# One core, 16 sequences of cross-attention and a quantised MLP: the first sequence is prepared in another order, GpSimd's last K split and the branch on the exactness flag move to later points, and SyncE's queue spreads the shift rows

## The edit

The first batch's preparation is reordered: VectorE takes K out of PSUM itself with two fused operations a chunk (copy with maximum, bfloat16 copy with minimum), so the separate range reductions `k_range` go; GpSimd splits K's second and third ranges; ScalarE helps with Q's halves and sends the first shift on its own queue; TensorE runs V's last two steps behind the flag, and 20 more 128x128 matmuls on ones stand between the preparation and the first unit. The constant rows of `k_rows` (`pad_rows`) are loaded as one half per buffer, ones and zeros together; the one for the second buffer comes after the MLP weights. In batch 0 the first two K chunks of batch 1 move from units 1 and 5 to units 5 and 9. In every batch GpSimd's last K split waits for the flag (`flag_ready`) where it waited for `xq_t_ready`, the branch on the flag moves from unit 33 to unit 39, behind that unit's values, VectorE's half of it and `split_shift` move behind the first half of the MLP's hidden rounding, and the shift is written and spread by SyncE's queue behind K's last range where GpSimd's did it. On VectorE `take_wo` goes ahead of `x_normal`.

```diff
+MAXIMUM_AT = STAGE_AT["v2"] - 2
+FIRST_AT = {**STAGE_AT, "k0": 5, "k1": 9}
+KEEP_WARM = 20
@@ sync
+            def load_pads(par):
+                sp.dma_start(k_rows[HEAD_ROWS:HALF, par, :, :], pad_rows[0:HALF - HEAD_ROWS, par]).then_inc(pads_in[par], DMA)
+                sp.dma_start(k_rows[HALF + HEAD_ROWS:HALF + ROWS, par, :, :], pad_rows[0:2, par]).then_inc(pads_in[par], DMA)
@@ spread(n, par)
                 write_k(n, len(SPLITS) - 1)
                 spread_k(n, par, len(SPLITS) - 1)
+                spread_shift(n, par)
+
+            def spread_shift(n, par):
+                sp.wait_ge(shift_ready, n + 1)
+                sp.dma_start(s_scratch.rearrange("t h q -> h t q"), shift_parts[:, :, :]).then_inc(shift_written, DMA)
+                sp.wait_ge(shift_written, DMA * n)
+                for a in range(2):
+                    row = HALF * a + HEAD_ROWS
+                    src = s_scratch.rearrange("t (p a) q -> a t p q", a=2)[a]
+                    sp.dma_start(q_rows[row:row + 2, par, :, :], src).then_inc(shift_spread, DMA)
...
-            for row in (HEAD_ROWS, HEAD_ROWS + 1, HALF + HEAD_ROWS, HALF + HEAD_ROWS + 1):
-                sp.dma_start(k_rows[row:row + 1, :, :, :], pad_rows[0:1]).then_inc(ones_in, DMA)
-            sp.dma_start(q_rows[HEAD_ROWS:HALF, :, :, :], pad_rows[1:, :, :, 0:SQ]).then_inc(q_pads_in, DMA)
+            load_pads(0)
+            sp.dma_start(q_rows[HEAD_ROWS:HALF, :, :, :], pad_rows[2:, :, :, 0:SQ]).then_inc(q_pads_in, DMA)
             write_k(0, 0)
+            spread_k(0, 0, 0)
             write_q(0)
-            spread_k(0, 0, 0)
+            write_k(0, 1)
             spread_q(0, 0)
-            write_k(0, 1)
             write_k(0, 2)
+            load(1)
             spread_k(0, 0, 1)
-            load(1)
             spread_k(0, 0, 2)
             sp.dma_start(w_raw[:, :, :], mlp_w).then_inc(mlp_w_in, DMA)
-            sp.dma_start(k_rows[ROWS:HALF, :, :, :], pad_rows[1:1 + HALF - ROWS]).then_inc(zeros_in, DMA)
+            load_pads(1)
@@ gpsimd
-            pool.wait_ge(q_pads_in, DMA)
-            spread_shift(0, 0)
+            split_k(0, 1)
+            pool.wait_ge(flag_ready, 1)
+            split_k(0, 2)
             def iteration(b, par, mlp, prep):
                 if prep:
                     inverse_root(b + 1, var_ready, var_eps, rstd, rstd_ready)
                     split_k(b + 1, 0)
+                    split_k(b + 1, 1)
                 if mlp:
                     inverse_root(b - 1, var2_ready, var_eps2, rstd2, rstd2_ready)
                 if prep:
-                    split_k(b + 1, 1)
-                if mlp:
-                    pool.wait_ge(xq_t_ready, b)
-                if prep:
+                    pool.wait_ge(flag_ready, b + 2)
                     split_k(b + 1, 2)
-                    spread_shift(b + 1, 1 - par)
@@ scalar: ahead of the first unit
+            halve(k_rest_ready, k_parts[:, MID, SPLITS[0]], k_rest[:, SPLITS[0]], k_halved)
+            halve(q_taken, q_parts[:, TOP, :], q32[:, :], q_topped)
+            halve(q_rest_ready, q_parts[:, MID, :], q_rest[:, :], q_halved)
+            act.wait_ge(v_ones_set, 1)
+            copy_v(0)
+            copy_v(1)
+            first_shift()
+            copy_v(2)
+            copy_v(3)
+            spread_first_shift()
@@ tensor: prepare
-                for i in range(len(CHUNKS)):
-                    make_k(n, i, None)
+                make_k(n, 0, None)
+                make_k(n, 1, None)
                 turn_x(n, stage_use("before", "x"))
+                make_k(n, 2, None)
+                make_k(n, 3, None)
                 make_q(n, stage_use("before", "q"))
-                for i in range(len(V_STEPS)):
-                    make_v(n, i, None)
+                make_v(n, 0, None)
+                make_v(n, 1, None)
                 make_bound(n, stage_use("before", "bound"))
                 make_flag(n, stage_use("before", "flag"))
+                make_v(n, 2, None)
+                make_v(n, 3, None)
                 exact_maximum(n, par, len(PREP_ORDER))
@@ tensor: iteration
-                    if prep and u == STAGE_AT["flag"]:
-                        exact_maximum(n, 1 - par, stage_use(b, "flag") + 1)
+                    if prep and u == MAXIMUM_AT:
+                        exact_maximum(n, 1 - par, stage_use(b, "v2"))
@@ tensor: behind prepare(0, 0)
+            for i in range(KEEP_WARM):
+                pe.matmul(stage[:, 0:P], ones[:, :], ones[:, :], start=True, stop=True)
@@ vector: prepare
                 x_moments(n)
-                split_k(0)
                 x_normal(n)
+                take_first_k(0)
+                split_first_k()
+                take_first_k(1)
+                split_first_k_again()
+                take_x(n)
+                take_first_k(2)
                 dve.wait_ge(consts_in, DMA)
-                x_bias(par)
-                split_k_again(0)
-                split_k(1)
+                take_first_k(3)
+                take_first_q()
...
-                split_k(2)
-                split_k_again(1)
-                take_x(n)
-                split_k_again(2)
-                take_q(n)
-                for i in range(len(CHUNKS)):
-                    k_range(i)
+                split_first_q()
+                x_bias(par)
+                split_first_q_again()
                 reach_of_q(n)
@@ vector: iteration
                     take_o(f)
-                else:
-                    skip(2)
+                    take_wo(f, other)
+                else:
+                    skip(3)
                 if prep:
                     x_normal(n)
-                if mlp:
-                    take_wo(f, other)
...
                     take_flag(n)
-                    exact_maximum(n, other)
...
                     take_v(n, other, 1)
-                    split_shift(n)
...
                 if prep:
+                    exact_maximum(n, other)
+                    split_shift(n)
                     take_v(n, other, 2)
```

More of the change, by code:

```diff
@@ L246, in build @@
         shift_spread = sem("shift_spread")
+        first_shift_written = sem("first_shift_written")
+        first_shift_spread = sem("first_shift_spread")
         out_stored = sem("out_stored")
         kv_w_in = sem("kv_w_in")
-        ones_in = sem("ones_in")
-        zeros_in = sem("zeros_in")
+        pads_in = [sem(f"pads_in{i}") for i in range(2)]
         q_pads_in = sem("q_pads_in")
@@ L292, in build @@
         k_split = sem("k_split")
+        first_split = sem("first_split")
         k_copied = sem("k_copied")
@@ L295, in build @@
         k_halved = sem("k_halved")
+        q_taken = sem("q_taken")
+        q_topped = sem("q_topped")
+        q_rest_ready = sem("q_rest_ready")
+        q_halved = sem("q_halved")
         v_ready = sem("v_ready")
@@ L343, in load_first @@
                 sp.dma_start(y_t[0:DC, cols], ctx_t[0][:, cols]).then_inc(y_first[i], DMA)
+            def load_pads(par):
+                sp.dma_start(k_rows[HEAD_ROWS:HALF, par, :, :], pad_rows[0:HALF - HEAD_ROWS, par]).then_inc(pads_in[par], DMA)
+                sp.dma_start(k_rows[HALF + HEAD_ROWS:HALF + ROWS, par, :, :], pad_rows[0:2, par]).then_inc(pads_in[par], DMA)
             def write_k(n, i):
                 cols = SPLITS[i]
-                sp.wait_ge(k_split, len(SPLITS) * n + (i + 1))
+                if n == 0 and i == 0:
+                    sp.wait_ge(first_split, 1)
+                else:
+                    sp.wait_ge(k_split, len(SPLITS) * n + i)
                 sp.dma_start(k_scratch.rearrange("t r k -> r t k")[:, :, cols], k_parts[:, :, cols]).then_inc(k_written[i], DMA)
@@ L393, in _ @@
             load_first(2)
-            for row in (HEAD_ROWS, HEAD_ROWS + 1, HALF + HEAD_ROWS, HALF + HEAD_ROWS + 1):
-                sp.dma_start(k_rows[row:row + 1, :, :, :], pad_rows[0:1]).then_inc(ones_in, DMA)
-            sp.dma_start(q_rows[HEAD_ROWS:HALF, :, :, :], pad_rows[1:, :, :, 0:SQ]).then_inc(q_pads_in, DMA)
+            load_pads(0)
+            sp.dma_start(q_rows[HEAD_ROWS:HALF, :, :, :], pad_rows[2:, :, :, 0:SQ]).then_inc(q_pads_in, DMA)
             write_k(0, 0)
+            spread_k(0, 0, 0)
             write_q(0)
-            spread_k(0, 0, 0)
+            write_k(0, 1)
             spread_q(0, 0)
-            write_k(0, 1)
             write_k(0, 2)
+            load(1)
             spread_k(0, 0, 1)
-            load(1)
             spread_k(0, 0, 2)
             sp.dma_start(w_raw[:, :, :], mlp_w).then_inc(mlp_w_in, DMA)
-            sp.dma_start(k_rows[ROWS:HALF, :, :, :], pad_rows[1:1 + HALF - ROWS]).then_inc(zeros_in, DMA)
+            load_pads(1)
+            sp.wait_ge(q_pads_in, DMA)
             spread(1, 1)
@@ L423, in _ @@
             sp.wait_ge(out_stored, DMA * (B + 1))
-            sp.wait_ge(zeros_in, DMA)
+            sp.wait_ge(pads_in[1], 2 * DMA)
         @block.gpsimd
@@ L483, in _, with halve, copy_v @@
         def _(act):
```

(81 more changed lines are left out.)

## The program it belongs to

```python
B, Sq, E = 16, 256, 128      # x
Sk, C = 1601, 96             # ctx_768
H, D = 16, 8
INNER = 512

def xattn(x, y):             # y = ctx_768
    q = (x @ wq + bq)        # per head: 16 heads of 8
    k = (y @ wk + bk)
    v = (y @ wv + bv)
    scores = einsum('bhqd,bhkd->bhqk', q, k) / sqrt(D)
    attn = softmax(scores, axis=-1)
    out = einsum('bhqk,bhkd->bhqd', attn, v)
    return out @ wo + bo

def ffn(x):                  # bitlinear: int8-like activations, ternary weights
    gate = silu(bitlinear(x, w_gate))
    up = bitlinear(x, w_up)
    return bitlinear(gate * up, w_down)

x = x + xattn(layernorm(x), ctx_768)
x = x + ffn(layernorm(x))
```

## Where the time went without the edit

| what | value |
|---|---|
| median of 3 runs | 951.82 us |
| the profiled execution's own time | 956.12 us |
| its span in the trace | 954.3 us |
| TensorE (PE) busy | 872.8 us, 91% |
| ScalarE (ACT) busy | 812.0 us, 85% |
| VectorE (DVE) busy | 530.5 us, 56% |
| GpSimd (POOL) busy | 183.4 us, 19% |
| mean granted TensorE clock | 0.965 |

### Its profile

One profiled execution on the slowest core, in us unless ns is written; L12 is line 12 of the kernel. 1 busy time (PEld: TensorE's weight loads), 2 busy tenths in 40 slices (PEclk: granted clock), 3 DMA queues, 4 the chain that ended last, 5 costly groups with the idle time before them and its releaser, 6 DMA issues.

```text
span 954.3 us, 20640 instructions
## 1 busy us (share of the span) xinstructions
PE 872.8 (91%) x7826; PEld 313.2 (33%) x7826; DVE 530.5 (56%) x1668; ACT 812.0 (85%) x884; POOL 183.4 (19%) x220
## 2 busy tenths in 40 slices
PE   6199999999999999999999999999999999999982
PEld 5033333333333333333333333333333333333221
DVE  6145564646556465655547465565756556464335
ACT  3079989998988999898899889899998989989980
POOL 0040211203121121302112031211213021220000
PEclk8589999999999999999999999999999999999995
DMA  4987472756547375764737465472657547464000
GB/s 107 164 136 122 88 118 68 128 83 108 110 86 117 73 120 85 111 113 79 118 73 122 79 110 112 83 119 73 117 88 108 112 80 116 85 108 56 2 17 6
DMA packets 99540, 90.65 MB, mean 95 GB/s; under 512 B 25587, under 2 KB 95828, under 8 KB 99412
## 3 DMA queue, kind: packets, MB, share of 16 engines
q1 hardware_dynamic: 81574, 84.73, 50.0%
q10 hardware_dynamic: 16320, 3.94, 3.4%
q0 software_dynamic: 1536, 0.54, 0.4%
HBM read 60.04 MB, written 25.18 MB: 89 GB/s over the span
## 4 chain that ended last, share of the span: by engine, by line
PE 63%; ACT 15%; DVE 10%; issue 4%; DVEq 4%; DMA 2%; ACTq 1%; SPq 0%; POOLq 0%; POOL 0%
PE acc L650 28%; PE scores L634 16%; ACT probs L503 14%; PE stage L547 6%; PE stage L556 5%; DVEq L865 2%; PE stage L663 2%; DVE k_span L859 1%; PE stage L572 1%; PE stage L678 1%; DVE gate_act L1051 1%; DVE reach L862 1%; PE stage L719 1%; ACT gate_tanh L508 1%; PE stage L579 1%
## 5 line engine op out<-in xcount | busy, mean ns | idle before, releaser
L503 ACT ACTIVATE probs<-scores 128x1024 f32<-128x1024 f32 (+1 forms) x832 | 788.3, 1040 | 102.7 <-PE scores L634 90.6
L650 PE MATMUL acc<-probs,v_ones 128*18 128x512 f32 (+1 forms) x3328 | 444.3, 602 | 0.6 <-issue 0.3
L634 PE MATMUL scores<-q_rows,k_rows 50*128 50x256 bf16 (+1 forms) x3328 | 266.2, 274 | 38.0 <-DMA q_rows<-s_scratch 16.9
L634 PEld LDWEIGHTS scores<-q_rows,k_rows 50*128 50x128 bf16 (+1 forms) x3328 | 125.1, 96 | 420.2 <-ACT probs L503 346.7
L650 PEld LDWEIGHTS acc<-probs,v_ones 128*18 128x18 f32 (+1 forms) x3328 | 58.8, 96 | 96.0 <-issue 49.2
L830 DVE TENSOR_SCALAR_CACHE_REDUCE k<-stage 128x512 f32<-128x512 f32 (+1 forms) x60 | 34.4, 573 | 100.2 <-PE stage L547 100.2
L432 POOL TENSOR_TENSOR rstd<-var_eps,minus_half 128x2 f32<-128x2 f32 x32 | 22.5, 702 | 331.4 <-DVE var_eps L885 331.4
L456 POOL TENSOR_TENSOR k_rest<-k,k_parts 128x512 f32<-128x512 f32 (+1 forms) x45 | 50.7, 1127 | 122.8 <-DVEq L1046 116.5
L874 DVE COPY v_ones<-stage 128x256 f32<-128x256 f32 (+1 forms) x120 | 39.1, 367 | 42.8 <-PE stage L556 42.7
L547 PE MATMUL stage<-y_t,kv_sb 97*128 97x512 f32 (+1 forms) x120 | 59.1, 575 | 0.6 <-DVEq L1104 0.5
L556 PE MATMUL stage<-kv_sb,y_t 97*128 97x128 f32 (+1 forms) x390 | 58.6, 289 | 0.0
(11 more groups left out here) (124 smaller groups left out, 610.3 us busy)
## 6 DMA issues: line engine op xcount, KB each, us to landing
k_rows<-k_scratch SPq DMA_DIRECT2D x192, 128.0 KB, 4.7
k_rows<-k_scratch SPq DMA_DIRECT2D x96, 144.2 KB, 5.4
k_scratch<-k_parts SPq DMA_DIRECT2D x32, 384.0 KB, 3.0
y_t<-ctx_t SPq DMA_DIRECT2D x15, 600.4 KB, 4.8
k_scratch<-k_parts SPq DMA_DIRECT2D x16, 432.8 KB, 3.2
q_rows<-q_scratch SPq DMA_DIRECT2D x96, 64.0 KB, 2.3
q_scratch<-q_parts SPq DMA_DIRECT2D x16, 192.0 KB, 4.9
x_in<-x SPq DMA_DIRECT2D x16, 128.0 KB, 4.7
```

Of the source, the lines that this page charges most:

```text
L503: act.activation(probs[0:n, probs_slot(par, u), :], scores[0:n, SLOTS[par][u], :], ACT.Exp, scale=SCORE_SCALE).then_inc(exped, 1)
L634: last = pe.matmul(scores[0:KEYS[t], SLOTS[par][u], a * BANK + i * SQ:a * BANK + (i + 1) * SQ], k_rows[rows, par, p, t * P:t * P + KEYS[t] ...
L650: last = pe.matmul(acc[32 * c:32 * c + VW, :], v_ones[0:n, par, t, g * STRIPS + c, :], pair, start=(t == 0), stop=(t == TILES - 1))
```

## Timing with the edit

Slower: a run takes 5.7% more time than it did.

The changed kernel takes 1007.88 us (median of 4 runs, 1003.78 to 1012.61) against 952.75 us before (median of 4): a ratio of 1.0571, 95% interval 1.0537 to 1.0604. It is 5.7% slower. The profiled execution has a span of 1008.4 us and a mean granted TensorE clock of 0.935, against 0.965 before.

The account below looks back on a forecast made before the run. It took VectorE's chain and two shift transfers to bound the beginning, and TensorE most of each batch, ScalarE only a stretch. 951.8 - 11 (beginning) - 9 (batches) gave about 932 us, 80% range 920 to 947.

Parts of the forecast that it names:

- the beginning: Before the first score unit: VectorE's chain to the shift and two small transfers get shorter, clock warmer; together 11 us less.
- the batches: In every batch, TensorE's waits for the branch and first up-projection leave: at most 17 us, some comes back, 9 us taken.
- Both leave: Each batch: TensorE's waits for the branch (7.5 us over 12) and first up-projection (9.4 us over 14) go; at most 17 us.
- the split now crowds VectorE around the second gate: Each batch: GpSimd's late K split slows VectorE there, giving back part of the at most 17 us, leaving 9 us.
- the term for K's last spread beside the next batch's transfers: Behind the flag in each batch: the prediction gave no cost for this spread delaying the next batch's transfers.
- the branch's 0.6 us a batch: Each batch: the branch costs TensorE about 0.6 us (7.5 us over 12 times), which leaves by moving to ScalarE's stretch.
- The way to a slower time that it named: Batch boundaries: late shift behind K's last spread on SyncE's queue, 2.5 us in 15 batches, some 978 us; chance slower 0.09.
- the shift 4 us sooner: At the beginning: VectorE's range reductions, about 3.8 us, go and its order is tighter, so the shift is ready 4 us sooner.
- its two transfers 5 us shorter: At the beginning: the shift's transfers, 12.8 us together, move to a hardware queue ahead of K's heavy spreads; estimated 8 us.
- the warm clock 2 us: At the first units: a warm TensorE clock gives another 2 us, an estimate.

## Review

### Why the prediction was wrong

The prediction was 932 us, from 952 less 11 for the beginning and 9 for the batches. Measured were 1007.88 us.

**The main cause.** GpSimd's last split of K moved from 9.2 us ahead of the flag to just behind it, and with it went what hangs on it: the write of K's last range and its spread over 96 partition rows, 865 KB, which keep the 16 DMA engines busy (0.81 of the time in the 6.3 us in which the shift's write waited to land). They now run in the stretch in which three transfers for the next batch's first units must land: the shift rows for unit 0, y for unit 1 and the transposed MLP activations for unit 3. With the split alone put back, the kernel took 938.98 us, 69 us less. With the split late but the spread held back until the three transfers had landed, it took 916.03 us, 92 us less than the change as made. Between these two, each order of the spread and the others made TensorE wait for one or two of the three: for the shift 23.5 us and y 38.1 us as changed (1008 us), for y 60.5 us with the shift sent first (1016 us; the profiled execution took 1025), for the activations 52.3 us with y sent first as well (1022 us).

**It takes two of the moves to lose this much.** The late split alone, on top of the new beginning and with the shift still on GpSimd's queue and the branch at unit 33, took 952.34 us, 6 us more than the new beginning alone (946.04 us). The late split with the shift on GpSimd's queue and the branch at unit 39 took 959.83 us. SyncE's queue and the later branch with the split early took 938.98 us, less than the new beginning alone. Only the late split and SyncE's queue together, in the order of the change, cost 62 us: there the shift's write stands behind K's last spread, and y's load stands behind the shift's landing and leaves 18.4 us behind the flag, where it leaves at 12.5 with the shift on GpSimd's queue.

**Where the time between the new beginning alone (946.04 us) and the whole change went.** The spans of the two profiled executions differ by 64.4 us (944.0 and 1008.4). TensorE's busy time grew by 29.1 us, from 877.4 to 906.5, with half-clock stretches at each batch boundary. Its idle time grew by the other 35.3 us: the waits for transfers from 6.0 to 61.6 us, less the waits for the up-projection and the branch, 9.3 and 8.5 us, which went. That makes 37.8 us; 2.5 us came back in smaller gaps.

**The step that failed.** The prediction said of the waits for the branch and for the first up-projection (which the early split delays): "Both leave", and that some comes back "since the split now crowds VectorE around the second gate". It priced the split as GpSimd time beside VectorE and nothing else. What counted was the transfer that the split releases: the term for K's last spread beside the next batch's transfers stood at nothing in the 932 us, without a reason, and beside the new beginning alone it cost 55.6 us more of waits for transfers and 29.1 us more of busy time, with the clock lower at each boundary. VectorE wasn't the victim: the up-projection's wait did go (9.4 us before, none after), and the branch's 0.6 us a batch also. With the spread held back, these gains show in the time: 916.03 us, below the forecast.

**The way to a slower time that it named** was the late shift on SyncE's queue behind K's last spread, with a wait of 2.5 us a batch, 978 us and a chance of 0.09. The sign and the place were right, the mechanism only in part. The wait for the shift was 1.6 us a batch. It left out the 2.7 us a batch for y, whose load stands behind the shift in SyncE's program, and the half clock.

**The beginning** was forecast at 11 us (the shift 4 us sooner, its two transfers 5 us shorter, the warm clock 2 us) and gave 8.5 us. The first two terms held and were a little small: in the chain of waits with the new beginning alone the shift's write starts at 24.9 us and not at 31.1, and from there to its rows' landing pass 7.7 us and not 13.7, so the first unit starts 12.2 us sooner (32.7 against 44.9 us). The warm clock came only in part: over the first 10 us of units the granted clock was 0.66, where it was 0.52; what that is worth in time no run shows. What was missed is that the second batch's transfers didn't come sooner by as much, and TensorE waited 6.0 us for y at the first boundary.

**The branch.** The forecast counted the 0.6 us for which it held TensorE. With the branch alone put back to unit 33 the kernel was 24.5 us slower than the change (1032.42 us), more than 0.6 us in each of 15 batches. The rest of this isn't explained. With the shift on GpSimd's queue the later branch gained nothing (959.83 against 952.34 us).

### What to carry to other kernels

When a step of an engine off the critical path is moved, list what its result releases, and place those transfers on a timeline from a fixed event, together with every transfer that the next stage needs; here 3.2 us of GpSimd work moved 1.3 MB of DMA. A bulk transfer that is needed late belongs behind those that are needed first, across all queues, and where they come from different engines that takes a wait on a semaphore and not an order in one queue. When an order is mended and the time stays, look whether the wait only went to the next transfer.

### What the runs showed of the hardware

- A small transfer beside a bulk one was slow on each of the three queues used. The 16 KB write of the shift landed in a median 6.4 us on SyncE's queue behind K's spread and in 6.1 us on GpSimd's queue beside it; with the spread out of the way it took 2.1 us on SyncE's. The transposed activations of unit 50 on ScalarE's queue took a median 2.5 us without the spread and 8.1 us with it.
- A wait of TensorE can cost more than its length. Around idle times of 2.58 and 2.16 us the granted clock was 0.62 over 12 us, and eight value matmuls took 1.91 in place of 1.05 us, as at the lower of the two levels, 1.2 and not 2.4 GHz. Not every wait does so: with the late split alone the clock stayed at 1.00 behind waits of 1.0 to 1.8 us and was 0.72 over 12 us behind those of 2.83 and 6.30 us. Nor does it take one: in the kernel before, the clock was 0.86 from 464 to 476 us, where TensorE had waited at most 0.7 us at a time in the 14 us ahead.
- GpSimd beside VectorE: the 128x2 `k_span` took a median 870 ns with GpSimd's split beside it and 228 ns without, and `reach` 726 and 485 ns. The Trainium skill, "GPSIMD Engine Reference", section "8. Key points", states that GpSimd shares its SBUF interfaces with VectorE and contends with some of its instructions; the trace agrees.
